# A graph network on one core: the first items written out by hand, and the last item finished in halves with two fused VectorE operations per graph

## What was changed

The slots before s = 1 (s = 0 for SyncE) are replaced on every engine by written-out lists of calls, in another order. The first half of the attention rows is loaded ahead of the rest, the rows of b2 go to `hb[:, 1]` with a semaphore of their own, and only item 1's input has an early buffer. For item 0 the row sj is made by TensorE, which turns a broadcast column into `util` in PSUM, and `masked` reads it there; item 0's turns wait graph by graph. For the last item the steps `residual`, `moments2`, `norm2`, gamma, beta and the input are left out of the slots; `finish` does each half as its product is ready, and normalizes with two operations per graph: (y - mean) * gamma, and then times rstd plus `xraw`, into which GpSimd has added beta to a second copy of the input ahead of time.

```diff
 PENS = 4
-EARLY = 2
+EARLY = 1
 LEAD = 3
 
 Item = namedtuple("Item", "q l g")
@@ -121,7 +121,7 @@
         rstd = {n: sb(f"rstd{n}", [P, GG]) for n in "012"}
 
         vec_rows = sc[0:NV, 0, 0:P]
-        b2_rows = xs[:, 1, 0:L]
+        b2_rows = hb[:, 1, 0:L]
         early = [hb[:, i] for i in range(EARLY)]
...
+
+            def load_attn_rows(first):
+                rows = attn_w.rearrange("l (t d) -> l t d", t=2)
+                if first:
+                    sp.dma_start(attn_rows[:, 0:1], rows[0:1].partition_broadcast(P)).then_inc(attn_in, 16)
+                    sp.dma_start(attn_bias[:], attn_b.partition_broadcast(P)).then_inc(attn_in, 16)
+                else:
+                    sp.dma_start(attn_rows[:, 1:L], rows[1:L].partition_broadcast(P)).then_inc(attn_rest_in, 16)
 
...
             def send_sj(i):
                 sp.wait_ge(dotj_n, i.q + 1)
-                wait(sp, sj_in, 16 * (i.q - 1))
+                wait(sp, sj_in, 16 * (i.q - 2))
                 sp.dma_start(sj_dram[i.q % 2], dots[:, 1]).then_inc(sj_sent, 16)
 
             def load_sj(i):
-                sp.wait_ge(sj_sent, 16 * (i.q + 1))
-                wait(sp, mask_n, i.q)
+                sp.wait_ge(sj_sent, 16 * i.q)
+                sp.wait_ge(mask_n, i.q)
                 sp.dma_start(sj_bc[:].rearrange("p j g -> p (j g)"),
                              sj_dram[i.q % 2].rearrange("j g -> (j g)").partition_broadcast(P)).then_inc(sj_in, 16)
 
...
-                if o and o.l == L - 1:
+                if s == ITEMS - 4:
+                    sp.wait_ge(x0_n, GG * NG)
+                    sp.dma_start(xraw[:], group(x, NG - 1)).then_inc(last_in, 16)
+                if o and o.l == L - 1 and o.q < ITEMS - 1:
                     for h in range(2):
                         gs = slice(h * HG, (h + 1) * HG)
                         sp.wait_ge(out_ready, 2 * o.g + h + 1)
                         sp.dma_start(group(out, o.g)[:, gs], xout[:, o.g % 2, gs]).then_inc(out_sent[o.g % 2], 16)
-                if t and t.l == L - 1:
+                if t and t.l == L - 1 and t.q < ITEMS - 1:
...
+                if p and p.l == 0:
                     load_adj(p)
                 if d:
                     send_sj(d)
                     load_sj(d)
 
             load_xraw(item(0))
+            load_attn_rows(True)
             load_small()
             load_adj(item(0))
             load_xraw(item(1))
-            load_b2_rows()
             load_weights(0)
             load_weights(1)
+            load_b2_rows()
             load_ln1_rows()
-            load_xraw(item(2))
             load_weights(2)
             load_weights(3)
+            load_xraw(item(2))
+            load_adj(item(1))
             load_ln2_rows()
-            for s in range(-6, ITEMS + 3):
+            load_attn_rows(False)
+            load_weights(4)
+            send_sj(item(1))
+            load_sj(item(1))
+            load_adj(item(2))
+            load_weights(5)
+            load_adj(item(3))
+            load_xraw(item(3))
+            send_sj(item(2))
+            load_sj(item(2))
+            for s in range(0, ITEMS + 3):
                 slot(s)
+            for h in range(2):
+                gs = slice(h * HG, (h + 1) * HG)
+                sp.wait_ge(last_ready, h + 1)
+                sp.dma_start(group(out, NG - 1)[:, gs], xout[:, (NG - 1) % 2, gs]).then_inc(out_sent[(NG - 1) % 2], 16)
             for i in range(2):
                 sp.wait_ge(out_sent[i], 16 * NG)
 
...
+            def bias_rows():
+                pool.wait_ge(ln1_in, 16 * 2)
+                pool.wait_ge(b2_in, 16)
+                pool.tensor_tensor(ln1_rows[:, 1], ln1_rows[:, 1], b2_rows, ALU.add).then_inc(ln1_ready, 1)
+
...
+            def last_input(i):
+                pool.wait_ge(last_in, 16)
+                for h in range(2):
+                    t = xraw[:, h * HG:(h + 1) * HG]
+                    pool.tensor_tensor(t, t, rows_of(ln2_rows[:, 1], i.l), ALU.add).then_inc(last_rows, 1)
+
+            def last_rstd(i):
+                for h in range(2):
+                    gs = slice(h * HG, (h + 1) * HG)
+                    pool.wait_ge(ve_n["2"], i.q + h + 1)
+                    pool.tensor_tensor(rstd["2"][:, gs], ve["2"][:, gs], halfs[:, gs], ALU.pow).then_inc(rstd_n["2"], 1)
...
                     h_gamma(b, 1)
-                if s == -3:
-                    pool.wait_ge(ln1_in, 16 * 3)
-                    pool.tensor_tensor(ln1_rows[:, 1], ln1_rows[:, 1], b2_rows, ALU.add).then_inc(ln1_ready, 1)
-
-            for s in range(-6, ITEMS + 3):
+                if s == ITEMS - 2:
+                    last_input(item(ITEMS - 1))
+
+            i0, i1, i2, i3 = (item(q) for q in range(0, 4))
+            make_rstd("0", i0.g)
+            make_rstd("0", i1.g)
+            make_rstd("1", i0.q)
+            make_rstd("0", i2.g)
+            bias_rows()
+            make_rstd("0", i3.g)
+            h_gamma(i0, 0)
+            h_gamma(i0, 1)
+            make_rstd("1", i1.q)
+            h_gamma(i1, 0)
+            h_beta(i0, 0)
+            h_beta(i0, 1)
+            h_gamma(i1, 1)
+            for s in range(1, ITEMS + 3):
                 slot(s)
...
+            def finish(i):
+                y = y2_of(i)
+                dve.wait_ge(out_sent[i.g % 2], 16 * 2 * (i.g // 2))
+                for h in range(2):
+                    gs = slice(h * HG, (h + 1) * HG)
+                    if h == 0:
+                        dve.wait_ge(ffn2_half, 1)
+                    else:
+                        dve.wait_ge(ffn2_n, C * (i.q + 1))
+                    dve.wait_ge(hb_n, 2 * i.q + h + 1)
+                    dve.tensor_tensor(y[:, gs], acc_of(i, h)[:], hb[:, i.q % 2, gs], ALU.add).then_inc(y2_n, 1)
+                    dve.wait_ge(y2_n, 2 * i.q + h + 1)
+                    for g in range(h * HG, (h + 1) * HG):
+                        dve.bn_stats(st["2"][:, g], y[:, g]).then_inc(st_n["2"], 1)
+                    dve.wait_ge(st_n["2"], GG * i.q + HG * (h + 1))
+                    dve.memset(fence[:], 0.0)
+                    for g in range(h * HG, (h + 1) * HG):
+                        dve.bn_aggr(mv["2"][:, g], st["2"][:, g]).then_inc(mv_n["2"], 1)
+                    dve.wait_ge(mv_n["2"], GG * i.q + HG * (h + 1))
+                    dve.tensor_scalar(ve["2"][:, gs], mv["2"][:, gs, 1], EPS, None, ALU.add).then_inc(ve_n["2"], 1)
+                dve.wait_ge(last_rows, 2)
+                for h in range(2):
+                    for g in range(h * HG, (h + 1) * HG):
+                        dve.scalar_tensor_tensor(out=y[:, g], in0=y[:, g], scalar=mv["2"][:, g, 0:1],
+                                                 in1=ln2_rows[:, 0, i.l], op0=ALU.subtract,
+                                                 op1=ALU.mult).then_inc(last_gam, 1)
+                    dve.wait_ge(rstd_n["2"], i.q + h + 1)
+                    for g in range(h * HG, (h + 1) * HG):
+                        dve.wait_ge(last_gam, g + 1)
+                        last = dve.scalar_tensor_tensor(out=y[:, g], in0=y[:, g], scalar=rstd["2"][:, g:g + 1],
+                                                        in1=xraw[:, g], op0=ALU.mult, op1=ALU.add)
+                    last.then_inc(last_ready, 1)
+
             def j_dots(i):
-                wait_x(dve, i)
-                wait(dve, sj_sent, 16 * i.q)
+                if i.q > 0:
+                    wait_x(dve, i)
                 if i.q == 0:
                     dve.wait_ge(attn_in, 16 * 2)
-                for g in range(GG):
+                elif i.q == 1:
+                    dve.wait_ge(sj_n, 1)
+                else:
+                    dve.wait_ge(sj_sent, 16 * (i.q - 1))
+                if i.q == BATCH:
+                    dve.wait_ge(attn_rest_in, 16)
+                for g in range(GG):
+                    if i.q == 0:
+                        dve.wait_ge(x0_n, g + 1)
                     last = dve.tensor_tensor_reduce(junk[:, g], x_of(i)[:, g], attn_rows[:, i.l, 1], 1.0, 0.0,
                                                     ALU.mult, ALU.add, dots[:, 1, g:g + 1])
                 last.then_inc(dotj_n, 1)
...
             def masked(i):
                 dve.wait_ge(pen_n, i.g + 1)
                 wait(dve, et_n, i.q)
-                dve.wait_ge(sj_in, 16 * (i.q + 1))
-                dve.tensor_tensor(sc[:], pen[:, i.g % PENS], sj_bc[:].rearrange("p j g -> p g j"),
-                                  ALU.min).then_inc(mask_n, 1)
+                if i.q == 0:
+                    dve.wait_ge(sj_n, 1)
+                    row = util[:].rearrange("p (g j) -> p g j", g=GG)
+                else:
+                    dve.wait_ge(sj_in, 16 * i.q)
+                    row = sj_bc[:].rearrange("p j g -> p g j")
+                dve.tensor_tensor(sc[:], pen[:, i.g % PENS], row, ALU.min).then_inc(mask_n, 1)
 
...
             def slot(s):
```

(213 more changed lines are left out.)

## The computation

```python
# x: (64, 128, 256) f32, adj: (64, 128, 128) int32; 3 layers, D = 256, H = 1024
h = relu(layernorm(x))                       # no gamma, no beta
for l in range(3):
    si, sj = h @ attn_w[l, :D], h @ attn_w[l, D:]
    scores = si[:, :, None] + sj[:, None, :] + attn_b[l]
    scores = where(scores >= 0, scores, 0.2 * scores)
    attn = softmax(where(adj + eye > 0, scores, -inf))
    h = layernorm(h + attn @ h) * g1[l] + beta1[l]
    ff = gelu(h @ W1[l] + b1[l]) @ W2[l] + b2[l]
    h = layernorm(h + ff) * g2[l] + beta2[l]
return x + h
```

## Where the time went without the edit

| | before |
|---|---|
| median of 3 runs | 1304.12 us (1303.55 to 1304.81) |
| the profiled execution's own time | 1305.02 us |
| span of its profile | 1303.2 us, granted clock 0.996 |
| busy, share of the span | PE 1238.5 us (95%), DVE 1108.3 us (85%), ACT 916.9 us (70%), POOL 655.4 us (50%) |
| PE busy in 0 to 50 us | 6.34 us |
| PE busy in 100 to 1270 us | 1166.98 of 1170 us |
| PE busy in 1290 to 1304 us | 0 us |

### Profiler output for the unedited kernel

One profiled execution on the slowest core, in us unless ns is written; L12 is line 12 of the kernel. 1 busy time (PEld: TensorE's weight loads), 2 busy tenths in 40 slices (PEclk: granted clock), 3 DMA queues, 4 the chain that ended last, 5 costly groups with the idle time before them and its releaser, 6 DMA issues.

```text
span 1303.2 us, 23032 instructions
## 1 busy us (share of the span) xinstructions
PE 1238.5 (95%) x7873; PEld 1122.6 (86%) x7873; DVE 1108.3 (85%) x3325; ACT 916.9 (70%) x1754; POOL 655.4 (50%) x538
## 2 busy tenths in 40 slices
PE   0599999999999999999999999999999999999995
PEld 0499999989898999999889999998989999999994
DVE  4788888899998878889999788889999887888764
ACT  2577777777787677668876776677778767766761
POOL 1225345546663554456556535544666455345546
PEclk9999999999999999999999999999999999999998
DMA  6211111012211000111230000001321100000111
GB/s 230 73 25 25 29 46 26 9 42 86 85 42 33 9 10 9 17 34 50 65 106 25 10 17 9 9 10 41 98 74 41 34 9 9 11 16 9 34 58 48
DMA packets 53088, 52.58 MB, mean 40 GB/s; under 512 B 9416, under 2 KB 45292, under 8 KB 52972
## 3 DMA queue, kind: packets, MB, share of 16 engines
q1 hardware_dynamic: 52972, 51.12, 13.9%
HBM read 42.62 MB, written 8.49 MB: 39 GB/s over the span
## 4 chain that ended last, share of the span: by engine, by line
PE 77%; DVE 17%; ACT 2%; issue 2%; DMA 1%; POOL 0%; SPq 0%; POOLq 0%; DVEq 0%
PE acc L748 34%; PE hbank L733 33%; PE acc L760 5%; DVE hid_lo L465 3%; PE util L771 3%; DVE xs L551 2%; PE util L780 1%; DVE xs L538 1%; DVE st L452 1%; DVE ve L447 1%; DVE st L545 1%; DVE st L482 1%; DMA xout<-in_L_gnn_W_dram 1%; DVE mv L445 1%; DVE sc L524 1%
## 5 line engine op out<-in xcount | busy, mean ns | idle before, releaser
L748 PE MATMUL acc<-w2hi,hid_hi 128*128 128x256 f32 x1536 | 446.1, 290 | 0.0
L630 ACT ACTIVATE hbank<-hbank,vec 128x512 f32<-128x512 f32 x384 | 253.6, 660 | 268.7 <-PE hbank L733 264.2
L748 PE MATMUL acc<-w2hi,hid_lo 128*128 128x256 f32 x1536 | 434.7, 283 | 0.0
L748 PE MATMUL acc<-w2lo,hid_hi 128*128 128x256 f32 x1536 | 434.4, 283 | 0.0
L354 POOL TENSOR_TENSOR rstd<-ve,halfs 128x4 f32<-128x4 f32 x112 | 120.5, 1076 | 507.1 <-DVE ve L447 502.1
L733 PE MATMUL hbank<-ht_hi,w1hi 128*128 128x512 f32 x768 | 311.6, 406 | 0.9 <-DVE ht_lo L556 0.9
L733 PE MATMUL hbank<-ht_lo,w1hi 128*128 128x512 f32 x768 | 302.7, 394 | 0.0
L748 PEld LDWEIGHTS acc<-w2hi,hid_hi 128*128 128x128 f32 x1536 | 293.6, 191 | 10.6
L748 PEld LDWEIGHTS acc<-w2lo,hid_hi 128*128 128x128 f32 x1536 | 293.6, 191 | 9.0
L733 PE MATMUL hbank<-ht_hi,w1lo 128*128 128x512 f32 x768 | 301.0, 392 | 0.0
L748 PEld LDWEIGHTS acc<-w2hi,hid_lo 128*128 128x128 f32 x1536 | 293.4, 191 | 0.0
(11 more groups left out here) (64 smaller groups left out, 1736.2 us busy)
## 6 DMA issues: line engine op xcount, KB each, us to landing
sj_bc<-sj_dram SPq DMA_DIRECT2D x48, 256.0 KB, 3.9
xres<-in_x_dram SPq DMA_DIRECT2D x16, 512.0 KB, 5.7
out_dram<-xout SPq DMA_DIRECT2D x32, 256.0 KB, 4.4
xraw<-in_x_dram SPq DMA_DIRECT2D x14, 512.0 KB, 4.3
xout<-in_L_gnn_W_dram SPq DMA_DIRECT2D x10, 512.0 KB, 5.1
adji<-in_adj_dram SPq DMA_DIRECT2D x16, 256.0 KB, 2.8
hb<-in_x_dram SPq DMA_DIRECT2D x2, 512.0 KB, 11.0
attn_rows<-in_L_gnn_attn_w_dram SPq DMA_DIRECT2D x1, 768.0 KB, 5.2
```

Of the source, the lines that this page charges most:

```text
L630: act.activation(hbank[k % HB][:], hbank[k % HB][:], ACT.Gelu, bias=b1c(i.l, c)).then_inc(gelu_n, 1)
L748: mm = pe.matmul(to, v[:, k % HID, of_g], w[:, i.l, c], start=c == 0 and n == 0 and g % HG == 0, stop=c == C - 1 and n == 2, skip_group_ch ...
```

## Measured

| | before | after |
|---|---|---|
| median | 1303.84 us (4 runs, 1302.84 to 1304.81) | 1281.71 us (4 runs, 1281.57 to 1282.31) |
| profiled execution | 1305.02 us | 1281.6 us |
| span of its profile | 1303.2 us | 1279.8 us |
| PE busy | 1238.5 us | 1240.6 us |

A forecast was written before the change was run, and what follows sets the result against it. The prediction took TensorE to bound the middle, so gains come only from the two ends: 1304.1 - 12 (front) - 6.2 (end) = about 1286 us, range 1279 to 1293.

The forecast's parts named there:

- the front: Start of the kernel: steady matmuls begin 18 us sooner, new TensorE waits take back about 6 us, leaving 12 us gained.
- the end: After the last matmul: a half starts 0.7 us earlier, eight fused operations of about 0.44 us follow the variance; 6.2 us less.
- The start of the steady matmuls: Front: steady matmuls begin near 37 us instead of 54.94, a gain of 18 us.
- The step that failed: Front: the first leaky ReLU still stands behind the rounding of the first weights, starting near 15 us instead of 31.7.
- The sj row: Front, item 0: the row's trip to DRAM and back, 3.70 + 3.44 us, becomes TensorE turns of an estimated 1.1 us.
- TensorE's waits in the first items: Front, first items: TensorE waits about 6 us because item 1 has less time in hand.
- Item 1's sj row: First items: this row still goes through DRAM, one cause of the about 6 us that TensorE waits.
- the cause that the prediction named: First items: VectorE's splits, input moments and dots come before item 1's first low parts; part of the about 6 us.
- The working behind 6.2: End: VectorE starts 0.7 us earlier, variance at 1290.8 us, eight fused operations, done at 1294.4 instead of 1300.6.
- The way to the other side: First two items: the written-out order starves TensorE, costing 19 us more than expected, 1305 us; chance of slower 0.02.

## Looking back

### Why the prediction was right, and which sizes in it were off

The prediction said 1286 us (1279 to 1293), as 12 us from the front and 6.2 from the end. The change took 1281.71 us against 1303.84. What it missed by, 4.3 us, lies nearly all in the front: with the old end put back, the new front alone was worth 15.6 us (1304.1 to 1288.4) where 12 were forecast, and the end 6.7 where 6.2 were.

**What made the kernel faster.** TensorE, which is busy nearly all the time in between, starts its steady matmuls at 34.2 us instead of 54.9 and has 9.0 us behind its last matmul instead of 15.5. New waits in the first two items take back 3.8 us. In the two profiled spans, 20.7 - 3.8 + 6.5 = 23.4 us. That is 1.3 us more than the medians differ by (22.1), because the traced execution of the kernel before took 1305.0 us, 1.2 above its median; so the 16.9 us that the traces give the front stand for the 15.6 of the medians.

**The start of the steady matmuls: forecast at 37 us, measured 34.2.** The step that failed was that the first leaky ReLU would still stand behind the rounding of the first weights, near 15 us. It started at 13.5 us, behind `masked` alone. The 15 us followed from no row either: with the weights landing at 16.6 us, as before, the rounding ends at 17.7; and of the 18 us that were put down as gained, the earlier leaky ReLU made only 16.7. The weights landed by 10.5 us, because the change also loads less ahead of them, and the cast ran beside the dots without a wait. With the old order of loads put back alone they landed at 15.5 us, and the kernel took 1284.5 us, 2.8 more. With the old lists alone, weights ahead of item 0, it took 1286.0 us, 4.3 more; with both, 1290.0 us, 8.3 more. So what the wait to 16.6 us cost the kernel before came from both, the late weights and the lists that put item 0 behind them; the prediction spoke of the lists and had nothing on the order of the loads.

**The sj row: forecast as 7.1 us of transfers that become 1.1 us of turns.** The traces bear out the trade for the kernel before: from dots to `masked` it had 7.3 us (23.4 to 30.7) and after it has 1.7 (11.1 to 12.8). Of the 17.9 us by which `masked` comes sooner, 9.0 come from item 0's values being ready sooner (10.6 against 19.7), 3.3 from the dots following them at once (they had stood behind item 1's moments) and 5.6 from the row. Another 2.9 us are won between `masked` and the steady matmuls (24.3 us before, 21.4 after). Yet in the new front the row's turn is worth more than those 5.6 us: with only the row sent through DRAM again the kernel took 1293.7 us, 12.0 more, since so early the 2 KB transfer lies behind weights and item 2's input and takes 8.33 us to land, and steady matmuls begin at 46.2 us. So the parts of the front can't be priced one by one and added: this 12.0 and the 8.3 us of lists and loads together are more than the 15.6 us of the whole front. The early start of item 0 needs the turned row for its full worth. That the turned row would bring less in the old front (5.6 us by the traces) is argued: no run has it there, and none puts item 1's moments back ahead of the dots.

**TensorE's waits in the first items: forecast 6 us, measured 3.8.** Item 1's sj row, which was to be a cause, came nearly in time: it landed at 32.3 us, and VectorE, busy 9.46 and 9.45 of 10 us in 20 to 30 and 30 to 40 us, waited 0.4 us for it. The largest single new wait was 1.4 us, for item 0's first low part. Two things ended together ahead of it at 43.5 us: item 2's dots on VectorE, the cause that the prediction named, and on ScalarE the first high part, behind item 2's first values and a table load of 1.28 us. The next, 1.2 us, is for item 1's normalized rows, which waited for GpSimd's rstd; that operation, beside `masked` of item 2 on VectorE, took 1.82 us where its median is 1.02. Together the two sizes, 2.8 us for the start and 2.2 for the waits, turn the forecast 12 us of the front into the 16.9 of the traces.

**The end: forecast 6.2 us, measured 6.5 in the traces.** With the whole end put back the kernel took 1288.4 us, 6.7 more; with the halves kept and only the fused operations put back it took 1287.7 us, 6.0 more. The fused operations carry it: eight of 0.44 us on VectorE, where six GpSimd operations of about 1.26 us had stood in a row. The working behind 6.2 had one slip: it named a start 0.7 us earlier and then left the variance at 1290.8 us, where it had been. The traces come near what it summed and show nothing of the 0.7 us: the last variance starts 3.1 us behind the last matmul in both kernels, and the eight operations end 6.4 us behind it, forecast 6.7.

What the halves add without the fused operations is small: 0.8 us as the difference of two medians whose runs overlap (1287.76 to 1288.79 and 1286.70 to 1288.05 us), and 1.1 us in their traces, from the last matmul to the end of the span (15.6 and 14.5 us). It does not come from an earlier variance, which starts 3.1 us behind the last matmul in both. The first half's rstd is ready while VectorE still works on the second half, so GpSimd's first multiplication starts 4.1 us behind the last matmul instead of 5.2.

**The way to the other side,** a starved TensorE in the first two items at 19 us more than forecast, did not come: the waits were shorter than forecast.

### What to carry to other kernels

Where an engine is busy nearly all of the middle, the time is to be had from its first and last microseconds, and the two are read separately: when does its steady work begin, and what follows its last instruction. At a front, read every engine's list together with the order of the loads, since a wait in the chain can be made by either; and keep small transfers off the path while bulk loads are in the queue. At an end, one engine with two fused operations per piece beats a hand-over to a slower engine for three.

### What the runs showed of the hardware that was not expected

- A 2 KB store issued while weights and an input were loading took 8.33 us to land, against 3.70 us in the kernel before and 2.21 us for item 1's row after the change. It landed 0.1 us behind item 2's input of 512 KB, which had been issued 0.7 us ahead of it.
- One penalty operation of VectorE, beside a 768-wide addition on GpSimd, took 1.83 us where the median of the 16 is 0.68. It started at 38.20 us and the addition ended at 39.48; the 1.15 us that it took longer are about that overlap of 1.28. The Trainium skill, "SBUF — State Buffer", section "Terms", says that VectorE and GpSimd share a pair of ports and that the one that has to wait stands fully blocked. This row agrees with it in size, and so does GpSimd's rstd of 1.82 us beside `masked`, which ended 0.94 us after rstd had started. Not every overlap shows it: VectorE's subtraction of weights that started at 36.58 us, inside GpSimd's rstd of 36.16 to 37.17, took its usual 1.22. The two rows are from the timeline of after:

```profile
37.13 2.35 POOL L394 TENSOR_TENSOR ln_rows<-ln_rows,hb 128x768 f32<-128x768 f32 x1
...
38.20 1.83 DVE L641 SCALAR_TENSOR_TENSOR pen<-adji,diag 128x512 bf16<-128x512 int32 x1
```

- `masked` took 0.68 us with the row read in order from PSUM, and 1.06 us with the row read in steps of four from `sj_bc`. The runs don't tell the place from the steps.
- The first steady matmuls are slow in both kernels. With 512 columns each takes 0.63 us and follows the one before at 0.43, up to 36.9 us after the change and up to about 59 us before it; later ones take 0.39 us and follow at 0.23. The granted clock of these stretches reads 1.00, so the rows leave the cause open.
